# Two places each for the attended and the mixed activations of layer 0, with a new order of pieces on every engine

## What was changed

x1 and x2 each get a second tile; batches of even and odd number use them in turn. Three waits in the pieces' text go back by one batch: `scaled1` on `xn2_done` and on `xacc_done`, `attended` on `xacc_done`. The arithmetic is the same. The lists of all engines (SyncE's loads and stores, GpSimd, ScalarE, TensorE, VectorE) stand in another order, and most of the 2,761 lines of the diff are such moved lines; below are the tiles, the waits and the beginnings of the lists of ScalarE and VectorE.

```diff
-            x1, x2, xn1 = (sb(n, [P, NT, C]) for n in ("x1", "x2", "xn1"))
+            xn1 = sb("xn1", [P, NT, C])
+            x1, x2 = ([sb(f"{n}_{h}", [P, NT, C]) for h in range(2)] for n in ("x1", "x2"))
...
                     def scaled1(b):
                         s.wait_ge(vn_done, b + 1)
-                        after(s, xn2_done, b)
-                        after(s, xacc_done, b)
+                        after(s, xn2_done, b - 1)
+                        after(s, xacc_done, b - 1)
...
                     def attended(b):
                         v.wait_ge(pv_done, b + 1)
-                        after(v, xacc_done, b)
+                        after(v, xacc_done, b - 1)
...
-                            m = v.scalar_tensor_tensor(out=x1[:, t, :], in0=pa[:, t * C:(t + 1) * C], scalar=ssum[:, t:t + 1],
+                            m = v.scalar_tensor_tensor(out=x1[b % 2][:, t, :], in0=pa[:, t * C:(t + 1) * C], scalar=ssum[:, t:t + 1],
...
-                        v.tensor_tensor(row[:, :, C:2 * C], x1[:, :, :], x2[:, :, :], ALU.add).then_inc(xacc_done, 1)
+                        v.tensor_tensor(row[:, :, C:2 * C], x1[b % 2][:, :, :], x2[b % 2][:, :, :], ALU.add).then_inc(xacc_done, 1)
...
# ScalarE's list
                     normal1(0)
                     normal0(1)
-                    scaled1(0)
                     out1(0)
                     out0(1)
                     high1(0)
+                    tanh1(0)
+                    scaled1(0)
                     tanh2(0)
                     exps(1)
-                    tanh1(0)
                     high2(0)
                     probs_out(1)
...
# VectorE's list
                     shift(1)
-                    total(1)
                     gated(0)
                     low(hi2_done, lo2_done)(0)
+                    total(1)
+                    attended(1)
                     mixed(0)
-                    both(0)
                     stats2(0)
-                    attended(1)
                     normal2(0)
                     stats1(1)
                     stats0(2)
+                    h_low(0)
+                    both(0)
                     norms1(1)
-                    h_low(0)
                     shift0(2)
...
                     mixed(1)
-                    both(1)
                     stats2(1)
                     attended(2)
                     normal2(1)
                     stats1(2)
                     stats0(3)
+                    norms1(2)
                     h_low(1)
-                    norms1(2)
                     shift0(3)
                     bids(1)
                     gate_up(0)(1)
+                    both(1)
                     gate_up(1)(1)
...
                     mixed(2)
-                    both(2)
                     stats2(2)
                     attended(3)
                     normal2(2)
...
# and later, batch 3
                     mixed(3)
+                    stats2(3)
                     both(3)
-                    stats2(3)
                     attended(4)
                     normal2(3)
```

More of the change, by code:

```diff
@@ L800, in _ @@
                     load_expert(7)(1)
+                    store_x3(0)
+                    store_text(0)
+                    load_small(6)
                     load_expert(0)(2)
+                    load_sums(1)
                     load_expert(1)(2)
@@ L1279, in _ @@
                     h_high(0)
-                    normal1(1)
                     sigs(0)
                     normal0(2)
-                    scaled1(1)
                     out0(2)
+                    normal1(1)
                     high3(0)(0)
@@ L1287, in _ @@
                     out1(1)
+                    exps(2)
                     high1(1)
-                    exps(2)
                     tanh1(1)
-                    tanh2(1)
+                    scaled1(1)
                     high2(1)
                     probs_out(2)
+                    tanh2(1)
                     out2(1)
@@ L1298, in _ @@
                     normal0(3)
-                    scaled1(2)
+                    out0(3)
                     high3(0)(1)
-                    out0(3)
                     high3(1)(1)
@@ L1304, in _ @@
                     high1(2)
+                    tanh1(2)
+                    scaled1(2)
+                    high2(2)
+                    tanh2(2)
                     exps(3)
-                    tanh1(2)
-                    tanh2(2)
-                    high2(2)
                     probs_out(3)
                     affine(0)
+                    out2(2)
                     t_high(0)
-                    out2(2)
                     h_high(2)
@@ L1316, in _ @@
                     normal0(4)
-                    scaled1(3)
                     relu(0)(0)
+                    square_high(0)(0)
+                    square(0)(0)
+                    relu(1)(0)
+                    square_high(1)(0)
                     high3(0)(2)
                     out0(4)
-                    square_high(0)(0)
-                    square(0)(0)
+                    relu(2)(0)
                     high3(1)(2)
-                    relu(1)(0)
-                    square_high(1)(0)
@@ L1326, in _ @@
                     out1(3)
-                    relu(2)(0)
                     high1(3)
                     exps(4)
+                    probs_out(4)
+                    square(2)(0)
+                    relu(3)(0)
                     square_high(2)(0)
-                    square(2)(0)
-                    probs_out(4)
-                    relu(3)(0)
+                    square_high(3)(0)
                     square(3)(0)
-                    square_high(3)(0)
                     tanh1(3)
+                    scaled1(3)
@@ L1350, in _ @@
+                    square_high(6)(0)
                     relu(7)(0)
-                    sigs(3)
-                    square_high(7)(0)
                     normal1(4)
                     normal0(5)
-                    scaled1(4)
                     high3(0)(3)
                     out0(5)
+                    high3(1)(3)
+                    square_high(7)(0)
+                    square(7)(0)
                     relu(0)(1)
-                    high3(1)(3)
+                    out1(4)
                     square_high(0)(1)
-                    square(7)(0)
+                    high1(4)
@@ L1362, in _ @@
                     square(0)(1)
-                    out1(4)
-                    high1(4)
+                    tanh1(4)
                     exps(5)
-                    tanh1(4)
+                    scaled1(4)
                     tanh2(4)
                     high2(4)
-                    probs_out(5)
                     normal_text(0)
@@ L1419, in _ @@
                     relu(4)(2)
+                    affine(3)
                     square_high(4)(2)
+                    out2(5)
                     relu(5)(2)
+                    relu(6)(2)
                     square_high(5)(2)
-                    affine(3)
+                    h_high(5)
                     square(5)(2)
-                    out2(5)
-                    relu(6)(2)
-                    h_high(5)
                     square_high(6)(2)
                     t_high(3)
-                    normal1(6)
                     sigs(5)
                     normal0(7)
-                    scaled1(6)
-                    out0(7)
-                    relu(7)(2)
-                    high3(0)(5)
-                    square_high(7)(2)
-                    square(7)(2)
-                    high3(1)(5)
-                    relu(0)(3)
-                    out1(6)
-                    square_high(0)(3)
-                    high1(6)
-                    exps(7)
-                    square(0)(3)
-                    tanh1(6)
+                    normal1(6)
+                    out0(7)
+                    high3(0)(5)
+                    high3(1)(5)
+                    out1(6)
+                    high1(6)
+                    relu(7)(2)
+                    relu(0)(3)
+                    square(7)(2)
+                    square_high(7)(2)
+                    square_high(0)(3)
+                    square(0)(3)
+                    exps(7)
+                    tanh1(6)
+                    scaled1(6)
                     tanh2(6)
@@ L1503, in _ @@
                     affine(5)
-                    out2(7)
-                    square(5)(4)
-                    h_high(7)
                     relu(6)(4)
                     sigs(7)
+                    square(5)(4)
                     square_high(6)(4)
+                    relu(7)(4)
+                    normal0(9)
+                    t_high(5)
                     normal1(8)
-                    normal0(9)
-                    scaled1(8)
+                    square_high(7)(4)
                     out0(9)
                     high3(0)(7)
-                    relu(7)(4)
                     high3(1)(7)
-                    square_high(7)(4)
+                    out1(8)
```

(118 more changed lines are left out.)

931 lines of the change are left out of this document (453 added, 478 removed).

## The computation

```python
x1 = x + attention(layernorm(x), ctx)            # "attended x"; softmax over 64 context rows
xln = ln(layernorm(x1))                          # layer 0's block normalizes twice
att_out = sigmoid(xln @ Wr) * (xln @ Wv) @ Wo
state   = xln @ Ws
x2 = layernorm(x1) + att_out                     # "mixed x"
h  = ln(x2)
winner = argmax(bids(h))                         # one of three experts for each token
out_rwkv  = square(relu(h @ K[e])) @ V[e]        # experts 0 and 1
out_trans = (h @ W1 * sigmoid(state @ W2)) @ W3  # expert 2
x3 = x1 + x2 + scale * (out of the winner)
... layer 1: quantized (ternary) attention and feed-forward, then a gated feed-forward
```

## The kernel as it stood

| what | us |
|---|---|
| median of 3 runs | 1672.72 (1668.34 to 1673.26) |
| the profiled execution, its own time | 1659.42 |
| its span in the trace | 1657.7 |
| TensorE (PE) busy in the span | 1386.5 (84%) |
| VectorE (DVE) busy | 1169.8 (71%) |
| ScalarE (ACT) busy | 946.9 (57%) |
| GpSimd (POOL) busy | 338.2 (20%) |
| mean granted TensorE clock | 0.921 of full speed |

### Profiler output for the unedited kernel

One profiled execution on the slowest core, in us unless ns is written; L12 is line 12 of the kernel. 1 busy time (PEld: TensorE's weight loads), 2 busy tenths in 40 slices (PEclk: granted clock), 3 DMA queues, 4 the chain that ended last, 5 costly groups with the idle time before them and its releaser, 6 DMA issues. The chain is left out here.

```text
span 1657.7 us, 26244 instructions
## 1 busy us (share of the span) xinstructions
PE 1386.5 (84%) x8305; PEld 1099.2 (66%) x8347; DVE 1169.8 (71%) x3025; ACT 946.9 (57%) x1433; POOL 338.2 (20%) x309
## 2 busy tenths in 40 slices
PE   7526688899999999999999978828877969999996
PEld 2214576778888888888888867716652237777775
DVE  5523547677777777877778675417988968898885
ACT  3212345555666566665657535438957147887873
POOL 1100111121102212021120110047500033344330
PEclk9857877999999999999999999968988979999998
DMA  6920012355445544545445566533300011111111
GB/s 174 335 61 18 32 63 82 120 171 168 131 133 177 178 131 156 171 147 172 158 151 194 179 225 201 193 111 104 86 13 0 0 39 39 65 57 57 61 53 39
DMA packets 115447, 192.50 MB, mean 116 GB/s; under 512 B 18256, under 2 KB 84384, under 8 KB 115296
## 3 DMA queue, kind: packets, MB, share of 16 engines
q1 hardware_dynamic: 97408, 146.70, 28.0%
q0 software_dynamic: 13664, 43.28, 7.5%
q10 hardware_dynamic: 4256, 1.07, 0.3%
HBM read 134.10 MB, written 57.98 MB: 116 GB/s over the span
## 5 line engine op out<-in xcount | busy, mean ns | idle before, releaser
L1238 ACT ACTIVATE hr_r<-pair 128x512 f32<-128x512 f32 x136 | 80.6, 594 | 174.5 <-PE pair L159 173.9
L157 PE MATMUL pair<-kv_ring,hr_lo 128*128 128x256 f32 x544 | 159.0, 292 | 9.8 <-DVE hr_lo L3180 7.9
L158 PE MATMUL pair<-kv_ring,hr_hi 128*128 128x256 f32 x544 | 155.3, 285 | 0.0
L159 PE MATMUL pair<-kv_ring,hr_hi 128*128 128x256 f32 x544 | 155.0, 285 | 0.0
L157 PE MATMUL pair<-th_hi,kv_ring 128*128 128x512 f32 x272 | 117.3, 431 | 34.5 <-issue 30.9
L4380 POOL DMA_INDIRECT ff<-x_scratch,slots x64 | 90.6, 1415 | 241.8 <-POOLq L3859 141.1
L1044 POOL DMA_INDIRECT rows_scratch<-row,slot x64 | 64.3, 1004 | 324.3 <-DVE slot L3119 263.4
L4400 ACT ACTIVATE ff<-pair,hbs,s1h 128x512 f32<-128x512 f32 x128 | 95.6, 774 | 53.6 <-PE pair L4470 49.0
L157 PEld LDWEIGHTS pair<-kv_ring,hr_lo 128*128 128x128 f32 x544 | 105.6, 194 | 17.3 <-DVE hr_lo L3180 11.2
L159 PE MATMUL pair<-th_hi,kv_ring 128*128 128x512 f32 x272 | 110.7, 407 | 0.0
L158 PE MATMUL pair<-th_lo,kv_ring 128*128 128x512 f32 x272 | 110.1, 405 | 0.0
(11 more groups left out here) (409 smaller groups left out, 4217.5 us busy)
## 6 DMA issues: line engine op xcount, KB each, us to landing
kv_ring<-expert_scratch SPq DMA_DIRECT2D x136, 512.0 KB, 3.7
acc_s<-rows_scratch SPq DMA_DIRECT2D x17, 528.0 KB, 5.0
xn_s<-rows_scratch SPq DMA_DIRECT2D x17, 512.0 KB, 4.4
x_scratch<-acc_s SPq DMA_DIRECT2D x17, 512.0 KB, 5.1
text_scratch<-text SPq DMA_DIRECT2D x17, 512.0 KB, 4.0
expert_scratch<-expert_space POOLq DMA_DIRECT2D x2, 4096.0 KB, 17.8
x_in<-in_x SPq DMA_DIRECT2D x16, 512.0 KB, 4.9
out<-ff SPq DMA_DIRECT2D x16, 512.0 KB, 2.9
```

The costliest lines, as they stand in the source:

```text
L157: pe.matmul(dst, st[1], mv[0], start=start, stop=False, skip_group_check=True)
L158: pe.matmul(dst, st[0], mv[1], start=False, stop=False, skip_group_check=True)
L159: return pe.matmul(dst, st[0], mv[0], start=False, stop=stop, skip_group_check=True)
L1238: s.activation(hr_r[:, c % 2, :], up_ps[:, (c % 2) * T:(c % 2 + 1) * T], ACT.Relu).then_inc(relu_done, 1)
```

## Measured

The kernel now needs 1.3% less time.

The kernel after takes 1646.32 us (median of 4 runs, 1643.14 to 1652.21) beside 1670.89 us of the kernel before (4 runs). The ratio is 0.9865, with a 95% interval of 0.9838 to 0.9892: 22.5 us less, between 18 and 27. The profiled execution took 1643.38 us, its span is 1641.7 us; that is 16.0 us less than the span before, whose profiled execution was one of the fastest of its kernel.

The account below looks back on a forecast made before the run. The prediction took layer 0 to be bound by TensorE's list once expert tiles run beside the batches. Terms of about 3.6, up to 1.7 and about 1 us summed to some 6 us, giving 1666 us, range 1654 to 1677.

Parts of the forecast that it names:

- Bound by TensorE's list: Layer 0, once expert tiles run beside the batches: TensorE busy 97.35 of 100 us at full clock, little to free.
- `both` off the chain, 3.6 us: Batches 0, 1 and 2: `attended` no longer waits for `both`, about 3 x 1.2 = 3.6 us off the chain.
- `attended` ahead of `mixed` in batch 0: Batch 0: next batch's `attended` goes ahead of `mixed`, up to 1.7 us, part taken back by GpSimd's power before `normal2`.
- `scaled1` off ScalarE's path, 1 us: Batch 0: `scaled1` leaves ScalarE's path ahead of `out1`, for about 1 us.
- The sum of the first batches, 6 us: Front's first batches: the terms sum to some 6 us, carried to the end of the kernel.
- In the steady stretch I count nothing: Steady stretch: no gain; idle 2.65 us in a hundred has other causes, and the new order may win or lose.
- The last tiles: After the first batches: no gain of their own forecast; TensorE's later work called unchanged and nearly gapless.
- The way to the slower side: 12 or so steady batches: 1 us more TensorE waiting each, ending about 1679 us; slower by over 0.3% has chance 0.17.

## Review

### Why the prediction was wrong: the pauses' price, and two stretches counted as nothing

The main cause of the measured gain (1670.9 to 1646.3 us, 22.5 us by the ratio) is the new order of the pieces in all of layer 0. The second places alone, in the old order, changed nothing (ratio 1.0009); they only permit a part of that order (`attended` of the next batch ahead of `both`). Nine traces, of kernels that have the new order in some stretches and the old one in others, put the savings at 8.5 us in the first batches (from the first to the fifth `mixed`, called the ramp), 8.8 in the steady stretch (to the sixteenth) and 6.8 in the last tiles, 24 in sum. Some 9 us of it is less waiting of TensorE; the other 15 are nearly the same matmuls done in less busy time, which goes with fewer stretches at half the granted clock.

- **Bound by TensorE's list: right.** The gain is mainly idle time of TensorE in the first batches (5.6 of 8.5 us) and mainly busy time at the lower clock later (7.9 of 8.8, 4.1 of 6.8).
- **`both` off the chain, 3.6 us: right.** With `both` of batches 0 to 2 put back in the kernel after, each of the three pauses ahead of the transposed rows grew by 1.1 us (batch 1's from 6.61 to 7.75) and the ramp from 187.9 to 191.3 us, 3.4 us.
- **`attended` ahead of `mixed` in batch 0, up to 1.7 us less what GpSimd takes back: right in kind.** Batch 0's pause fell by 1.5 us (7.75 to 6.24), batch 1's, where only `both` left, by 1.1; so some 0.4 us is left of the forecast 1.7.
- **`scaled1` off ScalarE's path, 1 us: right.** TensorE's wait for fm_a behind it fell from 2.22 to 1.16 us in the pair of traces. It lies ahead of the first `mixed`, so it is not in the ramp's 8.5 us: from the end of the wait for fm_a before that one to the first `mixed` the old order took 51.6 us in the mean of five traces and the new one 50.9 in four.
- **The sum of the first batches, 6 us: too small by some 3.** 8.5 us were measured in the ramp and 0.8 ahead of it. The forecast's terms are from VectorE's list and one piece of ScalarE's, none from the rest of the new order; 1.9 us of the missing part is the rest of TensorE's pause before the first tile's rows (6.37 us in the old order, 3.37 in the new, 4.51 with `both` put back).
- **"In the steady stretch I count nothing": this is the step that failed.** It read the idle 2.65 us in a hundred, in a stretch at the full clock, as all there was to lose; 8.8 us were gained there, 7.9 of them busy time. A short pause can cost more than its length, where the granted clock falls behind it: in the kernel before, a pause of 1.51 us for fm_c is followed by matmuls of 512 columns at 0.63 us and not 0.39 until some 8 us later. In four traces of the old order the clock fell within 3.3 us after 16 of the 24 such waits; it was at half for 17 to 38 us of the stretch, with the new order for 7 to 10. The old order had six such waits in the stretch, 6.9 to 8.0 us in sum, because `affine`, in some batches `square` too, which nobody waited for yet, stood ahead of `out2` on ScalarE. Moving `out2` ahead in those six batches of the kernel before, and nothing else, cut the waits to 1.2 us, made those batches as short as in the new order (310.8 us; new 311.4 to 313.9, old 316.1 to 321.4), and took 6.8 us (1 to 12.5) off the total. It does not show that the six waits are the whole: in that run the five other batches were no faster than in the old order, and the stretch took 576.3 us, where the new order takes 572.6 to 574.2. The idle sum of the stretch is nearly the same in both kernels (23.3 and 22.9 us), since the new order has other waits (3.1 us for loaded rows, 16.6 and not 14.0 us in which TensorE waited for nothing that the profile shows); fewer falls of the clock stand behind these.
- **The last tiles were not looked at, and so put at nothing: failed too.** The forecast carried the first batches' gain to the end over work of TensorE that it called unchanged and nearly gapless. TensorE was idle 27 us of 152 there before, and the new order gains 6.8 us. With the old order put back there alone, the stretch took 153.4 and not 147.7 us; TensorE waits 1.8 us for `collect` in all six traces with the old order there and 0.3 in the three with the new.
- **The way to the slower side** (1 us more of waiting in each of 12 batches) did not happen: TensorE's idle time in the steady stretch stayed the same.

The clock's part agrees with the Trainium skill, page "TensorE: Matmul & The Clock Gate", section "A second HAM failure mode: psum-queue depth-cycling": in a kernel of another kind, short idle times between groups of matmuls, if frequent enough, make the clock go back and forth, and throughput is lost to the falls and returns. These traces show both of its levels, 0.39 and 0.63 us for one shape, and in the steady stretch most of the falls stand behind pauses of 1.0 to 2.4 us.

Left open: which of the many moved pieces makes most of the remaining 5 us of the first batches; what in the steady stretch is not the six waits; what of the 6.8 us of the last tiles is not in the waits for `collect` and `hr_lo`; why the clock falls behind one pause and not behind an equal one in another trace; and why the runs with the new order only in the ramp (3.3 us less) and only behind it (11.3 us less) sum to 14.6 us and not to 22.5. In the trace of the former the ramp's 8 us were there, and the old order behind it spent more time at half clock than usual.

### What to carry to other kernels

A pause of TensorE, where it bounds, is to be priced with the clock behind it: look at the same shape's duration just after each pause, not at the sum of idle times. In an in-order list shared by two streams of work, look for a piece whose result nobody yet needs ahead of one that the bounding engine waits for; moving six of them took 6.8 us (1 to 12.5) here without a new buffer. A second place for a tile is worth what the order does with it: alone it was worth nothing (ratio 1.0009). In the kernel before ScalarE was never idle ahead of `scaled1`, and `attended` stood behind `both` on the same engine, so no wait ended on the single place.

### What the runs showed of the hardware

- The same list of 3517 matmuls in the steady stretch was busy 553.9 to 562.9 us in four traces; the new order's 3519 to 3521 were busy 549.3 to 551.3. The old order is not only slower, it varies more from one trace to the next.
- 48 matmuls of 256 columns in a pause of nearly 8 us kept the clock up for the 8 transposes behind it (1.06 and not 1.94 us); at the next pause, of 1.63 us, it went to half again.
- After the long pause of batch 1 the clock came back 14.5 to 15.1 us behind the start of the transposes in all five traces with the old order (at 221.7 us in the kernel before, where it was at half again from 225.1 to 231.9 us), 9.8 us behind it in two traces with the new order (at 216.0 us in the kernel after), and 18.5 us behind it in a third with the same new order there. Such differences between equal orders are a few microseconds of chance; of a single pair of traces only what other traces repeat should be believed.
